# A state space layer rewritten as one program of streams, with 32x32 matrix tiles and the six scaled levels of a chunk summed by GpSimd

### What does this kernel compute?

```python
proj = x @ W_in                       # 128 -> 1056 columns: z, x_raw, B, C, dt, lam, theta
dt = jnp.clip(jax.nn.softplus(dt_raw + dt_bias), 0.0001, 0.5)
ang = -jnp.cumsum(jnp.mean(dt, axis=-1, keepdims=True) * theta, axis=1)   # over the whole batch
Cr, Br = _rope(Cm, cos, sin), _rope(Bm, cos, sin)
log_dA = dt * A;  cum = jnp.cumsum(ch(log_dA), axis=2)                    # inside a chunk
dmat = jnp.exp(jnp.where(mask, cum[l] - cum[m], NEG))
sg = jnp.einsum('bclgn,bcmgrn->bclmgr', Cc, Bgc) * SCALE
y_intra = einsum(sg, dmat, xgc) + einsum(sb, dmat, xbc)
S = exp(cum[-1]) * S + st             # the state, from chunk to chunk
y = y_intra + SCALE * einsum(Cc, exp(cum), Sprev)
out = _rms(y * jax.nn.silu(z)) @ W_out
```

### Which lines change?

`ssm` is written anew as one block without loops over batches. The work is cut into streams (a group's fetch and norm, its projection, a batch's coefficients, a chunk's turning, dots, levels, sums and closing). Each stream names a planned time for each of its pieces, and `interleave`, which `layer1` already uses, writes the instructions of every engine in the order of these times. The plan gives a chunk 12 units, begins with chunk 0 at 105, and places the projection and the coefficients of the next batch among the chunks of this one. Times in the plan only set the order. Four PSUM banks go round between all short uses (`Uses`), with a semaphore for full and for free each.

The first combining moves into the same block: its fetches are issued by POOL and its adds by DVE, group by group; layer norm statistics are taken on POOL for each group of 4 tiles, the root by a power. The clearing of semaphores that stood behind the combining now stands ahead of it.

The levels change shape. Leaves and the levels of 8 and 16 lie inside blocks of 32 tokens, so only 4 blocks of 32x32 on the diagonal are computed: `near` has 4 masks of 32 columns in place of 6 of 128, and each rank of a level is 4 matmuls of 32x32 tiles with 256 columns, of which each has its own rows and its own output partitions in one PSUM bank. The level of 32 is two 32x32 tiles, the level of 64 one 64x64 tile, both from `far`, an unmasked copy by ACT. Turned B and C are stored for both ranks, one on partitions 0 to 63 and one on 64 to 127, and the state is kept twice. The six outputs are scaled in three operations of 512 columns, and POOL adds them all: two additions of 512 columns, one of 256, and the multiplication with silu(z). The halving addition of DVE is gone.

The diff at its core (the old function is removed whole; of the new one the parts that the text speaks of):

```diff
-                                        xw[:, i, 0:K_V].unsqueeze(3).broadcast_to([P, K_V, H, 16]), ALU.mult).then_inc(S["x_ready"], 1)
-                        E.wait("s_done", i + 1, NT)
-                        v.tensor_tensor(SM[:, i % 2], ps_s[:, i % 2].unsqueeze(1).broadcast_to([P, 6, 2, P]),
-                                        masks[:].unsqueeze(2).broadcast_to([P, 6, 2, P]), ALU.mult).then_inc(S["sm_ready"], 1)
...
-                        v.tensor_tensor(Y6[:].rearrange("p k (h d) -> p (k h) d", h=H),
-                                        ps_o.rearrange("p (q d) -> p q d", d=PD),
-                                        outp[:, i, 0:6, :].rearrange("p k h -> p (k h)").unsqueeze(2)
-                                        .broadcast_to([P, K_OUT * H, PD]), ALU.mult).then_inc(S["scaled"], 1)
-                        E.wait("scaled", i + 1, NT)
-                        v.tensor_tensor(Y6[:, 0:3], Y6[:, 0:3], Y6[:, 3:6], ALU.add).then_inc(S["halved"], 1)
-                        if i >= 1:
-                            finish(i - 1)
...
-                        for k in range(6):
-                            o = 0 if k < 2 else k - 1
-                            for r in range(R):
-                                t_.matmul(ps_o[:, o * DI:(o + 1) * DI], SM[:, i % 2, k, r, :], xr(i, k, r),
-                                          start=(k != 1 and r == 0), stop=(k != 0 and r == 1), skip_group_check=True)
-                        for r in range(R):
-                            ins = t_.matmul(ps_st, rot[:, i, r, :], xr(i, 6, r), start=(r == 0), stop=(r == 1))
-                        ins.then_inc(S["st_done"], 1)
-                        t_.matmul(ps_o[:, 5 * DI:6 * DI], bct[:, i % 2, 2, :], state[:, i % 2, :],
-                                  start=True, stop=True).then_inc(S["outs_done"], 1)
-                        if i + 2 < NT:
...
-                with dve.Fori(0, BATCHES) as b:
-                    E = Eng(dve, b)
-                    chain.enter(before, b, DVE_LINKS)
...
+        PERIOD = 12
+        FIRST = 105
+        K = [FIRST + PERIOD * n for n in range(TILES)]
+        G_AT = [(K[g * GROUP // NT * NT] - 105) + (12 if g % 2 else 0) for g in range(GROUPS)]
+        C_AT = [G_AT[2 * b + 1] + 35 for b in range(BATCHES)]
+        X_AT = [(K[(g // 2 - 1) * NT] + (58 if g % 2 else 22)) if g >= 2 else (C_AT[0] + 5.2 if g else 36) for g in range(GROUPS)]
+        streams = {}
...
+                def dots(n):
+                    yield -14
+                    uses.wait_read(pe, ("t", n))
+                    if n:
+                        pe.wait_ge(S["near_ready"], n)
+                        pe.wait_ge(S["far_ready"], n)
+                    for r in range(R):
+                        if r:
+                            yield -13
+                            pe.wait_ge(S["s_done"], 2 * n + 1)
+                        rows, o = slice(r * N, (r + 1) * N), ps_s[:, n % 2, r, :]
+                        k, q = bct[rows, n % 2, 0, :], bct[rows, n % 2, 1, :]
+                        for m in range(0, P, BLOCK):
+                            t_.matmul(o[m:m + 32, 0:32], k[:, m:m + 32], q[:, m:m + 32], start=True, stop=True, skip_group_check=True)
+                        for m in (0, 64):
+                            t_.matmul(o[m:m + 32, 32:64], k[:, m:m + 32], q[:, m + 32:m + 64], start=True, stop=True, skip_group_check=True)
+                        ins = t_.matmul(o[0:64, 64:128], k[:, 0:64], q[:, 64:128], start=True, stop=True, skip_group_check=True)
+                        ins.then_inc(S["s_done"], 1)
+                def next_state(n):
+                    yield -0.6
...
+                def near_level(n, o, k, x, r, start, stop):
+                    for m in range(0, P, BLOCK):
+                        rows = slice(m, m + BLOCK)
+                        ins = t_.matmul(o[rows], near[rows, n % 2, k, r, :], weighed(n, x, r, rows), start=start, stop=stop,
+                                        skip_group_check=True)
+                    return ins
+                def levels(n):
+                    yield 0
+                    pe.wait_ge(S["near_ready"], n + 1)
+                    pe.wait_ge(S["far_ready"], n + 1)
+                    pe.wait_ge(S["x_ready"], n + 1)
+                    pe.wait_ge(S["x2_ready"], n + 1)
+                    if n:
+                        pe.wait_ge(S["scaled"], 3 * n - 1)
+                    pe.wait_ge(S["zeroed"], 1)
+                    for k in range(2):
+                        for r in range(R):
+                            near_level(n, ps_o[0][:, 0:DI], k, k, r, k == 0 and r == 0, k == 1 and r == 1)
+                    for r in range(R):
+                        near_level(n, ps_o[1][:, 0:DI], 2, 3, r, r == 0, r == 1)
+                        ins = t_.matmul(ps_o[0][64:128, DI:], far[0:64, n % 2, r, 32:96], weighed(n, 2, r, slice(0, 64)),
+                                        start=(r == 0), stop=(r == 1), skip_group_check=True)
+                    ins.then_inc(S["o_done"], 1)
+                    yield 3
+                    if n:
+                        pe.wait_ge(S["scaled"], 3 * n)
+                    for r in range(R):
+                        near_level(n, ps_o[1][:, DI:], 3, 4, r, r == 0, r == 1)
+                        for m in (0, 64):
+                            ins = t_.matmul(ps_o[2][m + 32:m + 64, 0:DI], far[m:m + 32, n % 2, r, 0:32],
+                                            weighed(n, 5, r, slice(m, m + 32)), start=(r == 0), stop=(r == 1), skip_group_check=True)
+                    ins.then_inc(S["o_done"], 1)
+                    pe.wait_ge(S["state_ready"], n + 1)
+                    t_.matmul(ps_o[2][:, DI:], flat(bct[:, n % 2, 1:2, :]), state[:, n % 2, :], start=True, stop=True,
+                              skip_group_check=True).then_inc(S["o_done"], 1)
...
+                def far_levels(n):
+                    yield -10.8
+                    act.wait_ge(S["near_ready"], n + 1)
+                    if n >= 2:
+                        act.wait_ge(S["o_done"], 3 * (n - 1))
+                    s_.copy(far[0:96, n % 2], ps_s[0:96, n % 2, :, BLOCK:]).then_inc(S["far_ready"], 1)
...
+                def sum_up(n):
+                    yield 8.6
+                    pool.wait_ge(S["scaled"], 3 * n + 2)
+                    g_.tensor_tensor(ysum[:], Y6[:, 0:2], Y6[:, 2:4], ALU.add).then_inc(S["partial"], 1)
+                    pool.wait_ge(S["scaled"], 3 * n + 3)
+                    pool.wait_ge(S["partial"], 3 * n + 1)
+                    g_.tensor_tensor(ysum[:], ysum[:], Y6[:, 4:6], ALU.add).then_inc(S["partial"], 1)
+                    yield 9.6
+                    pool.wait_ge(S["partial"], 3 * n + 2)
+                    g_.tensor_tensor(ysum[:, 0], ysum[:, 0], ysum[:, 1], ALU.add).then_inc(S["partial"], 1)
+                    pool.wait_ge(S["partial"], 3 * n + 3)
+                    if n >= 2:
+                        pool.wait_ge(S["uss_ready"], n - 1)
+                        uses.wait(pool, ("u", n - 2))
+                    g_.tensor_tensor(u[:, n % 2, :], ysum[:, 0], zx[:, n % SLOTS, 0:256], ALU.mult).then_inc(S["u_ready"], 1)
+                def inverse_rms(n):
...
+                def near_levels(n):
+                    yield -12
+                    dve.wait_ge(S["s_done"], 2 * n + 2)
+                    if n >= 2:
+                        dve.wait_ge(S["o_done"], 3 * (n - 1))
+                    shape = [P, 4, R, BLOCK]
+                    v.tensor_tensor(near[:, n % 2], ps_s[:, n % 2, :, 0:BLOCK].unsqueeze(1).broadcast_to(shape),
+                                    masks[:].unsqueeze(2).broadcast_to(shape), ALU.mult).then_inc(S["near_ready"], 1)
...
+                def scale(n):
+                    for i in range(3):
+                        yield (4.3, 6.6, 7.2)[i]
+                        dve.wait_ge(S["o_done"], 3 * n + i + 1)
+                        if n:
+                            dve.wait_ge(S["u_ready"], n)
+                        v.tensor_tensor(Y6[:, 2 * i:2 * i + 2].rearrange("p k (h d) -> p (k h) d", h=H),
+                                        ps_o[i].rearrange("p (q d) -> p q d", d=PD),
+                                        outp[:, n % SLOTS, 2 * i:2 * i + 2, :].rearrange("p k h -> p (k h)").unsqueeze(2)
+                                        .broadcast_to([P, 2 * H, PD]), ALU.mult).then_inc(S["scaled"], 1)
...
+def transformer(nc, a, consts, out):
+    with ExitStack() as ctx:
+        core = Core(nc, ctx, a["L0_attn_x"], consts)
+        shared = ExpertRows(core)
+        with ExitStack() as held:
+            combine = Combine(core, held, shared, 0)
+            with ExitStack() as inner:
+                moe_ffn(core, "ffn1", Experts(core, inner, a, consts, shared, 0), combine)
+            ssm(core, "ssm", a, consts, combine)
```

1010 lines of the change are left out of this document (550 added, 460 removed).

### What does the profiler show before the change?

One profiled execution on the slowest core, in us unless ns is written; L12 is line 12 of the kernel. 1 busy time (PEld: TensorE's weight loads), 2 busy tenths in 40 slices (PEclk: granted clock), 3 DMA queues, 4 the chain that ended last, 5 costly groups with the idle time before them and its releaser, 6 DMA issues. The chain is left out here.

```text
span 1771.1 us, 28517 instructions
## 1 busy us (share of the span) xinstructions
PE 1194.0 (67%) x8800; PEld 811.3 (46%) x8800; DVE 1205.5 (68%) x2660; ACT 717.0 (40%) x1216; POOL 650.7 (37%) x787
## 2 busy tenths in 40 slices
PE   4279900438855866586478547992589888889894
PEld 4169900226523643364256426982444444444332
DVE  7979934286737754774668487984677787786653
ACT  2458800320131013111301206871178677768782
POOL 0456467015511640273136106645433244140100
PEclk9999955668976887698769658995689899999996
DMA  7035411100000000000000312340000000000000
GB/s 208 0 84 162 81 51 50 42 1 1 1 1 0 0 1 0 0 0 1 0 0 0 123 56 67 92 80 24 12 13 5 16 13 19 7 15 11 2 13 6
DMA packets 57418, 55.70 MB, mean 31 GB/s; under 512 B 11355, under 2 KB 45957, under 8 KB 57285
## 3 DMA queue, kind: packets, MB, share of 16 engines
q1 hardware_dynamic: 48196, 35.43, 6.6%
q0 software_dynamic: 9088, 18.63, 4.9%
HBM read 33.30 MB, written 20.73 MB: 31 GB/s over the span
## 5 line engine op out<-in xcount | busy, mean ns | idle before, releaser
L1814 ACT ACTIVATE l_probs<-l_ps 128x1024 f32<-128x1024 f32 (+1 forms) x320 | 287.9, 946 | 109.6 <-PE l_ps L1700 107.7
L709 POOL DMA_INDIRECT ffn_yg<-y_rows,ffn_index x156 | 155.9, 999 | 162.9 <-POOLq L470 96.9
L1206 PE MATMUL ssm_ps<-ssm_X,ssm_SM 128*128 128x256 f32 x768 | 201.4, 426 | 9.0 <-DVE ssm_Y L1351 9.0
L1719 PE MATMUL l_ps<-l_probs,l_vs 128*32 128x512 f32 (+3 forms) x1536 | 165.9, 521 | 30.0 <-DVE l_oTs L2046 16.2
L1206 PEld LDWEIGHTS ssm_ps<-ssm_X,ssm_SM 128*128 128x128 f32 x768 | 162.9, 216 | 39.9 <-issue 12.1
L792 ACT ACTIVATE ffn_hT<-ffn_ps_h,experts_b1T,experts_scales 128x256 f32<-128x256 f32 x312 | 150.8, 563 | 25.4 <-PE ffn_ps_h L739 24.4
L256 POOL DMA_INDIRECT combine_og<-o_rows,combine_place x128 | 127.4, 995 | 55.4 <-issue 36.1
L1018 POOL TENSOR_TENSOR ssm_X<-ssm_zx,ssm_xw 128x1024 f32<-128x1024 f32 x32 | 68.3, 2140 | 201.7 <-PE ssm_ps L1211 135.0
L1091 ACT COPY ssm_bct<-ssm_ps 64x384 f32<-64x384 f32 x32 | 15.1, 472 | 310.8 <-PE ssm_ps L1159 310.8
L2037 DVE TENSOR_TENSOR l_probs<-l_probs,last_tri 128x256 f32<-128x256 f32 x256 | 102.2, 437 | 39.3 <-ACT l_probs L1814 37.9
L1700 PE MATMUL l_ps<-l_qkT 32*128 32x512 f16 (+3 forms) x768 | 110.2, 339 | 18.3 <-ACT l_probs L1814 16.1
(11 more groups left out here) (314 smaller groups left out, 2818.6 us busy)
## 6 DMA issues: line engine op xcount, KB each, us to landing
o_rows<-ffn_out_sb SPq DMA_DIRECT2D x78, 128.0 KB, 1.9
y_rows<-ffn_y SPq DMA_DIRECT2D x8, 512.0 KB, 3.0
kept_w<-experts_w SPq DMA_DIRECT2D x16, 256.0 KB
experts_w<-kept_w SPq DMA_DIRECT2D x16, 256.0 KB, 5.4
ffn_yg<-y_rows,ffn_index POOLq DMA_INDIRECT x156
x_res<-in_L_attn_x SPq DMA_DIRECT2D x4, 512.0 KB, 6.3
prep_raw<-in_L_ffn_W SPq DMA_DIRECT2D x1, 2048.0 KB, 10.7
prep_raw<-in_L_ffn_W SPq DMA_DIRECT2D x8, 256.0 KB, 6.4
```

The lines of the kernel that those rows point to most:

```text
L709: g_.indirect_dma_start(yg[:, i % RING, j].rearrange("p n d -> p (n d)"), None, w.y_rows.ap(), bass.IndirectOffsetOnAxis(ap=index[:, n:n + ...
L1206: t_.matmul(ps_o[:, o * DI:(o + 1) * DI], SM[:, i % 2, k, r, :], xr(i, k, r), start=(k != 1 and r == 0), stop=(k != 0 and r == 1), skip_gr ...
L1719: ins = t_.matmul(ps_o[VP * h:VP * h + VP, q0 % H:q0 % H + width], vs[:, s % 2, kb, h, :], probs[:, n % PSLOTS, i, at:at + width], start=( ...
L1814: s_.activation(probs[:, w % PSLOTS, i:i + n, 0:width], ps_s[w % 2][:, i:i + n, 0:width], ACT.Exp, scale=SCALE / (UNIT * UNIT)).then_inc(S ...
```

### What were the times without the change?

| | |
|---|---|
| median of 3 runs | 1775.69 us (1751.07 to 1775.83) |
| the profiled execution | 1772.93 us, of which 1771.1 us are the span from first to last instruction |
| mean granted TensorE clock | 0.833 of 2.4 GHz |
| busy in the span | PE 1194.0, PEld 811.3, DVE 1205.5, ACT 717.0, POOL 650.7 us |
| first combining | 227 to 310 us |
| `ssm` | 317 to 994 us, batches begin at about 328, 496, 663 and 830 us |
| second moe, then `layer1` | 998 to 1771 us |

### What did the forecast say?

TensorE (14.4 us) and GpSimd (15.1) almost level were to bound a chunk period of 15.0 us; `ssm` would end at 326+465 = 791 instead of 994.3, -203, giving 1573 us, range 1492 to 1675.

### What happened to the run time?

Faster: a run takes 12.1% less time than it did.

The changed kernel takes **1550.5 us** (median of 4 runs, 1546.2 to 1556.3), the one before beside it 1763.4 (1751.1 to 1775.8): ratio 0.879, 95% interval 0.870 to 0.889. The forecast was 1573 in 1492 to 1675. The profiled execution took 1550.6, its span is 1548.8, where that of the kernel before is 1771.1.

The account below looks back on a forecast made before the run.

Parts of the forecast that it names:

- Start and tail: Ends of `ssm` around the chunk periods: chunk 0 begins at 310 us, and the tail takes about 16 us.
- TensorE per period: TensorE's work in one chunk period, including its share of the next batch's front, summed to 14.4 us, bounds 13.0 to 16.5.
- seven more changes of tile shape: TensorE in a chunk: 6 changes of tile shape become 13, each leaving a gap of 0.2 us, +1.4 us.
- Near levels: Small-tile levels of a chunk: four passes begin within 0.1 us of each other, about 3.6 us of TensorE.
- Rival 4: Near levels: small tiles writing one PSUM bank do not run at once; P = 25.5 us, +123, 1898 us; chance 0.08.
- Below PE: VectorE's work in a chunk period sums to 11.0 us, below TensorE's 14.4 us.
- above 85%: Sign to look for: GpSimd busy for above 85% in the steady part, its sum 15.1 us a period.
- VectorE's wait for GpSimd's `u`: Each VectorE scaling waits for GpSimd's previous `u`, due one period before; costed at nothing.
- Rival 2: GpSimd and VectorE work with two SBUF inputs add up: 17.2 us a period, -135, 1640 us; chance 0.2.
- Rival 3: Waits of the coefficient chain in strict queues stop the chunk's own work: P = 20.3 us, -39, 1737 us; chance 0.1.
- P: The chunk period in `ssm`, now holding all the work: 15.0 us, TensorE and GpSimd almost level; break-even 21.6 us.
- The clock: TensorE's granted clock near 1.0 in the steady part; a tenth of it at half clock adds about 1.3 us to P.

Follow-up runs that it names:

- two_y: Changed kernel with a second buffer for the scaled levels, so VectorE's scaling waits for GpSimd's result of two chunks ago; 1552.9 us.
- early_fetch: Changed kernel with expert rows fetched one tile per chunk and added up later, norms and normalizing earlier, from the second batch on; 1545 us, ratio 0.883.
- serial_tiles: Changed kernel with all four near passes of one 32x32 tile issued behind each other before the next tile's; +53 us.
- both: Changed kernel with early expert-row fetches, second-half rotations 18 units later and the halving addition on VectorE; 1531.7 us.
- both_two_y: The kernel of both with a second buffer for the scaled levels added; 1529.9 us.

### Why the prediction came out right, and where it was not

The time was off by 22 us of 213 (by the end of `ssm`, without the spread of the medians, 225 for 203), and **the mean period by 0.65 us (14.35 for 15.0); the mechanism behind that mean was wrong.** It held through errors on both sides, which is luck.

- *Start and tail.* 311.1 for 310 and 13.6 for 16. These sums came out; the start's held although 25 fetches stand in it and not 16, and its terms were not read one by one.
- *TensorE per period.* 12.05 for 14.4. For the chunk without a front the sum was 11.7; the light periods have 8.7. Too high by 3.0: the level of 32 was costed as four pass times of its own and runs in the near level's (0.9); the state's part (L1180) takes 0.65 for 1.08, as its two halves run at once (0.4); the dots take 1.2 for 1.7 and the turning 0.65 for 0.8 (0.7). The last 1.0 is most of the 1.4 set down for seven more changes of tile shape, for which the timeline has hardly a gap. For what a front adds it was too low: 12.05 less 8.7 is 3.3 for 2.7, which includes what the chunks' own passes lose at a mean clock of 0.88.
- *Near levels.* Ten groups of four in 2.36 us: 0.236 a group, 16 of them 3.8, for 3.6. Rival 4 is refuted: tiles on different partitions of one bank ran together in every chunk looked at, and the 1984 near passes keep TensorE busy for only 138.5 us in the 31 periods, where at 0.215 each, one after another, they would take 427. The rule in "TensorEngine Tiling (Array Packing)", section "Restrictions and Gotchas", of the Trainium skill, that different row tiles cannot access one bank at the same time, does not describe these rows.
- *VectorE.* 11.5 for 11.0, time held up included. "Below PE" was right as a mean and wrong in place: in the two coefficient periods it is the one at 94 and 95%.
- *GpSimd.* Busy for 11.2 for 15.1, 78% where "above 85%" was to show. The 512-column additions were sized right, 1.26 alone and 3.6 to 3.7 beside `X`; groups of POOL over the 31 periods:

```profile
L1394 POOL TENSOR_TENSOR ssm_ysum<-ssm_ysum,ssm_Y 128x512 f32<-128x512 f32 x30 | 67.3, 2243 | 4.3
...
L1391 POOL TENSOR_TENSOR ssm_ysum<-ssm_Y 128x512 f32<-128x512 f32 x30 | 40.4, 1345 | 51.8 <-DVE ssm_Y L1601 51.7
L1402 POOL TENSOR_TENSOR ssm_u_out<-ssm_ysum,ssm_zx 128x256 f32<-128x256 f32 x30 | 29.7, 990 | 2.4
L1408 POOL TENSOR_SCALAR ssm_ums<-ssm_uss 128x1 f32<-128x1 f32 x29 | 23.7, 816 | 21.8 <-ACT ssm_usq L1330 19.7
```

  The second addition meets `X` in some chunks, (2243-1260) x 30 = 29 us, and in others it is the small operation, 18 us, the product with silu(z), (990-725) x 30 = 8 us, or once the first addition, 2.5 us. Together 1.9 us a period, where the sum had 2.6 for `X` and 1.8 for other work. Its own 10.7 was too high as well; it held 0.9 of waits, which are not busy time. VectorE's wait for GpSimd's `u`, costed at nothing, is 21.6 us in 16 chunks; two_y takes most of it away and gains nothing.
- *Rival 2, turns at the port.* It is what bounds the last batch: GpSimd's 6.7 plus `X` 2.8 is 9.5, seen as 9.5 to 9.7. The operation that needs 0.19 us and took 2.79 ended 0.05 us behind `X`. The trace agrees with the Trainium skill, "SBUF — State Buffer", section "Who interferes with whom", that the loser of the port blocks fully. It costs 0.9 us in few periods, as overlapped batches have slack for it.
- *Rival 3, the written order.* This was given 0.1 and, as a mechanism, is the larger part of the truth; its price, 20.3 a period, is not. The forecast took P as one number in which all engines' work lies evenly; the plan puts the fetches of four tiles into one chunk and a chain of coefficients into two. Rows show VectorE waiting 25.7 us for fetched rows and TensorE 10.0 for `y`, 13.5 for a bank and 9.1 for `thm` over the 31 periods, with chunk work queued behind; early_fetch took 16 us out of the periods by moving rows alone, of which the start took 7.5 back.
- *The clock.* "Near 1.0" was wrong: 0.88, which is about a quarter of the steady part at 1.2 GHz. At the prediction's own 1.3 us for each tenth that is 3 us of P. It named this and VectorE's queue standing at the coefficients as the signs that the time would be wrong; both came, and the time was right, because TensorE's sum was still 2.4 too high with the slow clock in the measured 12.05.

**The step that failed** is the one from sums per period to a period: max of the means. The sums themselves (12.05, 11.5, 11.2) would have given 12 to 12.5 and 700 us as `ssm`'s end. What the sums leave out, work placed unevenly and waits from one queue to the next (15 and 10 us in the third batch), adds 2.3 us a period, 70 us in all, and an overestimate of TensorE (14.4 for 12.05) and of GpSimd (15.1 for 11.2) stood in for it. Shown by runs: the gain without overlap, the price of the order of fetches, of VectorE's work in the heavy periods (one run), of halving on GpSimd, and TensorE as the bound of the light periods, upward by serial_tiles. Not shown: that a lighter TensorE would shorten the light periods, what the clock by itself costs the heavy ones, and how far a plan could even the batches out. The sums of the changed kernel would allow 107 of 132.5; the best plans tried, both and both_two_y, have 117 to 120.

### What carries over to other kernels?

When work of two stages is merged, cost the period where each piece is placed, not the mean: list for each period the engine that is fullest and what waits in each queue behind a piece of the other stage. Spread transfers one piece a period and place the consumer a period behind the issue: that took 14 us out of one batch here, but what is moved into the start can delay it. And ask of a sum moved to GpSimd what runs on VectorE's two-input operations in the same period: its own time and theirs add up (6.7 + 2.8 = 9.5), whatever buffers there are.

### What did the hardware show that was not expected?

- Six 32x32 tiles ran at once, four on the diagonal and two off it, writing to two banks in the same steps of 0.215 us; leaving the four out saved nothing (1.05 us for the level of 32 with or without them).
- The issue order among small tiles sets how many overlap: 48 passes took 3.0 us in groups of four tiles, 5.45 with all passes of a tile next to each other, and not the 10.3 of one at a time.
- A GpSimd operation on one column took 2.79 us beside VectorE's `X` and 0.19 alone; in the second-buffer kernel `X` in turn took 4.41 for 2.81 behind a weighing of 1.93.
